# Un-normalised rows for three of the six layer norms: centred weights, and the inverse root applied at PSUM or through a diagonal product

## The chip, the cores and the metric

One Trainium2 chip, eight cores, one launch. The batch has two items; four cores share an item, and each of the four repeats the whole chain of layers for its item, except that it produces only its own 32 of the 128 output columns at the end. No core waits for another. The metric is the device time of the slowest core in microseconds; the median of three runs of the kernel before is 154.61 us (154.29 to 155.29).

## The reference, cut to what matters

Six residual layers follow one another on x of shape (2, 128, 128), with a context of 2048 rows. Every layer reads a layer norm of x and adds its result to x:

```python
def _layernorm(x, axis=-1, eps=1e-05):
    m = jnp.mean(x, axis=axis, keepdims=True)
    v = jnp.var(x, axis=axis, keepdims=True)
    return (x - m) / jnp.sqrt(v + eps)

x = x + cross_attention_1_head(ln(x), ctx, mask)            # "L0_xattn"
x = x + chunked_memory_read(ln(x), W_write, W_read, decay)  # "L0_attn"
x = x + mixture_top2_of_8(ln(x), w_gate, w_fc, w_proj)      # "L0_ffn", gelu
x = x + cross_attention_16_heads(ln(x), ctx, fside, mask)   # "L1_xattn"
x = x + causal_self_attention(ln(x), W_qkv, b_qkv)          # "L1_attn"
x = x + soft_mixture_16_experts(layer_norm_of(x))           # "L1_ffn"
```

The layer norm has no gain and no offset in front of the first five layers. With C = I - 1/128 (a matrix that subtracts the mean) and r = 1/sqrt(v + eps) for a row, ln(x) W = r (x C) W = r x (C W): the mean can be taken out of the weights, and r is a factor for a whole row that can be applied later.

## The kernel before

The rows of x (128 positions) lie on the 128 partitions, x0 to x5 one after another. Each engine has its own instruction list, written out by hand in the order in which it runs, and semaphores join them; there is no planner. `link` on VectorE waits for the instruction just issued, `step` does not.

**A layer norm** is `normalise(x, k)`: two statistics instructions and one addition on VectorE (L550 to L552), an inverse square root on GpSimd (`inverse_root`, L325), then the normalised rows xn on VectorE (L556). TensorE turns them (`transpose_rows`, L895, into PSUM bank 6), VectorE copies them back to `xt` (`keep_transpose`, L560), and only then do the products with the weights start.

**Memory read (x1 to x2).** TensorE multiplies W_write by W_read (L974), then makes two of four quarters of the values of the sixteen-head attention (`project_values`, L981, four chunks of 128 context rows each), then turns the rows, makes scores (L990) and values (L991). ScalarE copies `write_read`, two quarters of values, widens the second mask (L426, two halves) and then copies the memory's values to t0 (L428). VectorE has, beside this, the third bf16 part of the keys to make (`third_part`, L618, four pieces).

**Mixture (x2 to x3).** Router logits (L1000) and the hidden layer of all experts (L1001) from the turned rows; VectorE ranks the logits (L675 to L690) while ScalarE takes their exponential, loads the table for gelu and does gelu (L435). VectorE weighs the hidden values (L694), TensorE turns them (L1008), ScalarE and VectorE copy a half each (L438, L701), and eight passes on TensorE (L1012) give the output, added on VectorE at L704. The values' last two quarters stand in TensorE's list at x2 and in the middle of the mixture.

**Queries and heads (x3 on).** The queries come from one product (L1020), are scaled at L710 and split into three bf16 parts, spread over partitions on TensorE (L1030), and `scores(0)` is the first L1049. From there on each of sixteen heads runs the same loop on all engines.

**Keys through DRAM.** The three bf16 parts of the keys are written to DRAM by SyncE (L264) as VectorE and ScalarE finish them, and read back into another layout (L270, L272), in four groups of four heads and two tiles. A tile's load waits until all three parts of its half are saved; the first tile's third part is saved after `k_parts` has counted 2, the second tile's after 4.

**Self attention (x4 to x5).** After the heads, TensorE turns eight tiles of slot embeddings (L1134), ScalarE copies them in one instruction (L485), and TensorE turns the rows and makes queries, keys and values (L1140 to L1142).

`keep_busy` (L900) issues products of ones on TensorE whose results nobody reads, so many at each place as `BUSY` says.

Of the kernel before, what the change touches and what calls it, by code (L numbers as in the profile page):

```python
# [12 lines left out]
ALU = mybir.AluOpType  # L13
# [30 lines left out]
KEY_GROUPS = ((0, 1, 2, 3), (4, 5, 6, 7), (8, 9, 10, 11), (12, 13, 14, 15))  # L44
# [5 lines left out]
BUSY = {"loads": 8, "context": 6, "gates": 2, "queries' rows": 5, "query parts": 3, "first exponentials": 2,  # L50
        "soft mixture's rows": 5, "normalised heads": 2, "output's rows": 2, "self attention's rows": 4,
        "self attention's queries": 2, "self attention": 2, "self attention's weights": 2}
# [31 lines left out]
var_ready rstd_ready xn_ready xnt_psum xnt_ready  # L84
# [3 lines left out]
decay_exp decay_one decay_log rw_psum rw_ready v0_psum v0_ready st_psum sm_ready ro_psum  # L88
# [30 lines left out]
def build(nc, a, out, k_dram):  # L119
    with ExitStack() as ctx:  # L120
# [64 lines left out]
        write_read = sb("write_read", [128, 128])  # L185
# [6 lines left out]
        heads_sb = sb("heads_sb", [128, 2 * N])  # L192
        cols = sb("cols", [128, 96])
# [182 lines left out]
        def _(act):  # L376
# [42 lines left out]
            act.wait_ge(s["rw_psum"], 1)  # L419
            act.activation(write_read[:, :], ps[:, 5, 0:128], ACT.Copy).then_inc(s["rw_ready"], 1)  # L420
            copy_values(0)
            copy_values(1)
            act.wait_ge(s["mask1_in"], 16)
            for half in range(2):
                row = mask1[:, half * HALF:(half + 1) * HALF]
                act.activation(row, row.bitcast(I32), ACT.Copy, scale=-MASKED, bias=MASKED).then_inc(s["mask1_ready"], 1)  # L426
            act.wait_ge(s["v0_psum"], 1)
            act.activation(t0[:, :], ps[:, 7, 0:N], ACT.Copy).then_inc(s["v0_ready"], 1)  # L428
            copy_values(2)
# [3 lines left out]
            for k in range(2):  # L433
                at = slice(k * 256, (k + 1) * 256)
                act.activation(hid[:, at], ps[:, 4, at], ACT.Gelu).then_inc(s["gelu0_ready"], 1)  # L435
            copy_values(3)
            act.wait_ge(s["ht_psum"], 1)
            act.activation(hid_t[:, 0:2, :].rearrange("p k n -> p (k n)"), ps[:, 6, 0:256], ACT.Copy).then_inc(s["ht_first"], 1)  # L438

# [42 lines left out]

            act.wait_ge(s["se_psum"], 1)
# [4 lines left out]

            act.wait_ge(s["k2_psum"], 1)
# [44 lines left out]
        def _(dve):  # L534
# [13 lines left out]
            def normalise(xin, k, between=None):  # L548
# [3 lines left out]
                dve.tensor_scalar(ve[:, :], mv[:, 1:2], EPS, None, ALU.add).then_inc(s["var_ready"], 1)  # L552
                if between:
# [49 lines left out]
            dve.tensor_copy(folds[:, 129:385], ps[:, 7, 129:385]).then_inc(s["fold_ready"], 1)  # L603
            dve.wait_ge(s["decay_log"], 1)
# [47 lines left out]
            normalise(x[1], 1, lambda: third_part(0, 0))  # L652
# [3 lines left out]
            third_part(0, 1)  # L656
# [9 lines left out]
            link(dve.scalar_tensor_tensor(out=x[2], in0=ps[:, 6, 0:N], scalar=alpha, in1=xb[:, :], op0=ALU.mult, op1=ALU.add))  # L666


            normalise(x[2], 2, lambda: third_part(1, 1))
            embedding_statistics(0, 1)  # L670
            keep_transpose(2)
# [3 lines left out]
            link(dve.tensor_copy(l, ps[:, 7, 0:E0]))  # L675
# [12 lines left out]
            embedding_statistics(2)  # L688
            dve.wait_ge(s["router_exp"], 1)
            link(dve.scalar_tensor_tensor(out=wts, in0=rank, scalar=1.5, in1=ex, op0=ALU.is_lt, op1=ALU.mult))  # L690
            for k in range(2):
# [7 lines left out]
            embedding_statistics(3, 4)  # L699
# [4 lines left out]
            link(dve.scalar_tensor_tensor(out=x[3], in0=ps[:, 5, 0:N], scalar=pair, in1=x[2], op0=ALU.mult, op1=ALU.add))  # L704


            normalise(x[3], 3, lambda: embedding_statistics(5, 6, 7))
            keep_transpose(3)
# [9 lines left out]

            for t in range(8):
# [65 lines left out]
            link(dve.tensor_tensor(x[4], ps[:, 5, 0:N], xb[:, :], ALU.add))  # L785
# [554 lines left out]
```

## Time and profile before

| | |
|---|---|
| Median of the runs | 154.61 us |
| The profiled execution | 154.91 us |
| Its span, slowest core (7) | 153.0 us |
| Spans of the other cores | 150.3 to 151.8 us |
| TensorE busy | 138.0 us, 90% |
| VectorE busy | 110.5 us, 72% |
| ScalarE busy | 90.0 us, 59% |
| GpSimd busy | 55.8 us, 36% |

How to read it: the span runs from the first to the last instruction of a core; the execution's time is 1.9 us longer than the slowest span. A busy TensorE includes the products of ones and does not say that TensorE sets the time. The chain of waits follows, from the last instruction back, what each step waited for; the timeline shows the same stretch with all engines and with the idle time in front of an instruction in brackets.

### The profile page before, as it was taken

How to read it: one execution, taken by the hardware profiler on the slowest of the kernel's cores; microseconds unless marked ns; L12 is line 12 of the kernel's file. 1: busy time of each engine (PE TensorE's matmuls, PEld its weight loads, DVE VectorE, ACT ScalarE, POOL GpSimd, SP SyncE). 2: the span in 40 equal slices, each digit the busy share in tenths (PEclk: the TensorE clock that was granted, in tenths of full speed). 3: DMA queues.
4: the chain of work that ended last, by engine and by line, in shares of the span. 5: the costliest groups of instructions: out<-in, count | busy, mean ns of one | idle time of the engine just before them, and what ended most of it. 6: DMA issues, size and time to landing. Idle time of an engine off the chain costs nothing.

```text
span 153.0 us, 2912 instructions; the slowest of 8 cores (150.3 to 153.0 us)
## 1 busy us (share of the span) xinstructions
PE 138.0 (90%) x1098; PEld 95.7 (63%) x1098; DVE 110.5 (72%) x249; ACT 90.0 (59%) x148; POOL 55.8 (36%) x65
## 2 busy tenths in 40 slices
PE   7799998668968999799999999999998868999993
PEld 7693588465854775466666656666857656464552
DVE  0515687776467588999999999999555446989852
ACT  3805496924612776999898989898810312954440
POOL 4105000220013936576666667676793110000000
PEclk9999999955697559999999999999999999999999
DMA  5999999936388888999400000000995000000000
GB/s 138 244 281 335 298 327 352 360 94 178 95 160 174 146 173 208 375 318 312 163 0 4 0 0 6 0 2 4 214 219 120 0 0 0 0 0 4 0 2 9
DMA packets 5438, 20.32 MB, mean 133 GB/s; under 512 B 944, under 2 KB 1072, under 8 KB 4400
## 3 DMA queue, kind: packets, MB, share of 16 engines
q1 hardware_dynamic: 5424, 20.13, 46.9%
q8 instruction: 9, 0.15, 0.4%
q14 instruction: 5, 0.04, 0.1%
HBM read 18.54 MB, written 1.59 MB: 132 GB/s over the span
## 4 chain that ended last, share of the span: by engine, by line
PE 75%; DVE 8%; issue 8%; ACT 3%; DMA 2%; POOL 2%; POOLq 0%; DVEq 0%
PE ps L1068 20%; PE ps L1087 10%; PE ps L1049 6%; PE ps L1183 4%; PE ps L900 3%; PE ps L921 3%; PE ps L1030 3%; PE ps L955 2%; PE ps L981 2%; PE ps L926 2%; DMA start<-in_start 2%; PE ps L1192 2%; POOL rstd L325 2%; PE ps L1203 2%; PE ps L1160 1%
## 5 line engine op out<-in xcount | busy, mean ns | idle before, releaser
L363 POOL TENSOR_TENSOR weighted<-pc,g_t 128x512 f32<-128x512 f32 x30 | 37.8, 1283 | 20.1 <-ACT pc L458 20.1
L737 DVE CUSTOM_DVE_ANT_0 lg<-ps,mask 128x2048 f32<-128x2048 f32 x16 | 36.6, 2290 | 4.8 <-PE ps L1049 4.3
L1068 PEld LDWEIGHTS ps<-start,lg 128*128 128x128 f32 x256 | 28.7, 145 | 13.1 <-issue 7.5
L1068 PE MATMUL ps<-start,lg 128*128 128x128 f32 x256 | 35.9, 287 | 0.9 <-ACT lg L449 0.9
L449 ACT ACTIVATE lg<-lg,cols 128x2048 f32<-128x2048 f32 x16 | 32.1, 2004 | 7.8 <-DVE cols L737 7.7
L747 DVE TENSOR_TENSOR weighted<-ps,g_t 128x512 f32<-128x512 f32 x34 | 21.8, 683 | 1.7 <-PE ps L1068 1.7
L325 POOL TENSOR_TENSOR rstd<-ve,minus_half 128x1 f32<-128x1 f32 x6 | 4.1, 679 | 37.3 <-DVE ve L552 37.3
L900 PE MATMUL ps<-ones 128*128 128x128 f32 x90 | 16.5, 339 | 1.0 <-POOL ones L328 1.0
L1087 PE MATMUL ps<-weighted,v 128*32 128x256 f32 x256 | 16.7, 384 | 0.0
L458 ACT ACTIVATE pc<-ps 128x512 f32<-128x512 f32 x30 | 16.1, 583 | 0.5 <-PE ps L1068 0.5
L900 PEld LDWEIGHTS ps<-ones 128*128 128x128 f32 x90 | 15.0, 249 | 1.8 <-POOL ones L328 1.0
L1049 PE MATMUL ps<-keys_space,queries 56*128 56x512 bf16 x64 | 11.0, 426 | 0.4 <-DVE cols L737 0.4
L1087 PEld LDWEIGHTS ps<-weighted,v 128*32 128x32 f32 x256 | 6.9, 109 | 5.4 <-issue 2.0
L444 ACT ACTIVATE queries<-ps 128x512 bf16<-128x512 f32 (+2 forms) x5 | 2.5, 510 | 7.4 <-PE ps L1030 7.4
L895 PE MATMUL ps<-start,xn 128*128 128x128 f32 x6 | 2.3, 378 | 4.7 <-DVE xn L556 4.7
L519 ACT ACTIVATE weighted<-ps 128x256 f32<-128x256 f32 x8 | 3.1, 384 | 5.6 <-PE ps L1192 5.6
L981 PEld LDWEIGHTS ps<-second,context 128*128 128x128 f32 x32 | 5.6, 263 | 1.0 <-issue 1.0
L981 PE MATMUL ps<-second,context 128*128 128x128 f32 x32 | 5.8, 348 | 0.0
L409 ACT ACTIVATE lg<-lg,cols 128x512 f32<-128x512 f32 x4 | 3.2, 804 | 3.6 <-DVE cols L600 3.6
L1183 PE MATMUL ps<-context,lg 128*64 128x256 f32 x32 | 5.1, 395 | 0.0
L497 ACT ACTIVATE lg<-ps,cols 128x128 f32<-128x128 f32 x4 | 1.4, 366 | 6.3 <-DVE cols L812 6.3
L921 PE MATMUL ps<-context,t 128*128 128x512 f32 x8 | 5.0, 779 | 0.0
(238 smaller groups left out, 212.2 us busy)
## 6 DMA issues: line engine op xcount, KB each, us to landing
keys_space<-k_dram SPq DMA_DIRECT2D x24, 128.0 KB
early<-in_wu SPq DMA_DIRECT2D x1, 2048.0 KB, 9.4
context<-in_wg SPq DMA_DIRECT2D x1, 2048.0 KB, 16.8
keys_space<-in_bgu SPq DMA_DIRECT2D x2, 1024.0 KB, 10.7
k_dram<-saved SPq DMA_DIRECT2D x6, 256.0 KB, 5.5
context<-in_ctx_t SPq DMA_DIRECT2D x1, 1024.0 KB, 7.1
early<-in_mask SPq DMA_DIRECT2D x1, 1024.0 KB, 10.2
context<-in_ctx_r SPq DMA_DIRECT2D x1, 1024.0 KB, 14.1
```

The source lines that it names most:

```text
L363: pool.tensor_tensor(weights[i // 2 % 2][:, 4 * q:4 * q + 4, i % 2, :], pc[:, n % COPIES, :].rearrange("p (c n) -> p c n", c=4), g_t[:, 4 ...
L449: act.activation(ring[i % 3], ring[i % 3], ACT.Exp, bias=mn[:, i % 3:i % 3 + 1], scale=-1.0, accum_out=den1[:, i:i + 1]).then_inc(s["exp_r ...
L458: act.activation(pc[:, n % COPIES, :], ps[:, BANK[i, q], :], ACT.Copy).then_inc(s["pt_copied"], 1)
L737: dve.tensor_tensor_reduce(ring[i % 3], ps[:, 0:4, :].rearrange("p a n -> p (a n)"), mask1[:, :], 1.0, FAR, ALU.add, ALU.min, mn[:, i % 3: ...
L747: dve.tensor_tensor(weights[i // 2 % 2][:, 4 * q:4 * q + 4, i % 2, :], ps[:, BANK[i, q], :].rearrange("p (c n) -> p c n", c=4), g_t[:, 4 * ...
L900: mm(ps[:, bank, 0:128], ones[:, :], ones[:, :], start=True, stop=True)
L921: mm(ps[:, q, :], t0[:, :], ctx_t[:, q * 512:(q + 1) * 512], start=True, stop=True).then_inc(s["s0_psum"], 1)
L981: ins = mm(ps[:, q, n * 128:(n + 1) * 128], ctx_t[:, t:t + 128], w["wv1"], start=True, stop=True)
L1049: ins = mm(ps[:, 2 * tile + half, :], queries[rows, i, :], keys[rows, i, half * 512:(half + 1) * 512], start=True, stop=True)
L1068: ins = tp(ps[:, bank, n * 128:(n + 1) * 128], ring[i % 3][:, c * 128:(c + 1) * 128], ident)
L1087: ins = mm(ps[32 * j:32 * j + 32, VALUE_BANKS[g], 0:256], v[:, c, 32 * (i // 4):32 * (i // 4) + 32], weights[g % 2][:, c, :, :].rearrange( ...
L1183: ins = mm(ps[64 * j:64 * j + 64, bank + p % 2, 0:F1], slots_t[:, 2 * p + j, :], weight[:, 2 * p + j, :], start=True, stop=True)
```

## The change

`normalise` is kept for x0, x1 and x5. For x2, x3 and x4 the raw rows are turned as soon as x is there, and the statistics run beside it:

```diff
+            def transpose_raw(k):
+                pe.wait_ge(s["x_ready"], k - 1)
+                tp(ps[:, 6, 0:N], x[k], ident).then_inc(s["xnt_psum"], 1)
+            def row_statistics(xin):      # L550 to L552 alone
+            def root_on_diagonal(k):
+                dve.wait_ge(s["rstd_ready"], k + 1)
+                dve.tensor_scalar(diag, ident, rstd[:, :], None, ALU.mult).then_inc(s["diag_ready"], 1)
```

`centre` (identity less 1/128, one VectorE instruction after the first attention's scores) is multiplied on TensorE with four weights, and ScalarE copies each result over the weight:

```diff
+            mm(ps[:, 5, 128:128 + E0], centre, w["wgate_t"], ...)   # copied together with write_read
+            mm(ps[:, 4, :], centre, w["wfc_t"], ...)                # both right behind L974
...
+            mm(ps[:, 5, 0:128], centre, w["wq1"], ...)              # behind the mixture's hidden layer
...
-            keep_busy("normalised heads", 2)
+            mm(ps[:, 7, 0:384], centre, w["wqkv_t"], ...)           # after the heads
```

The root r is applied in three ways. In the mixture, as the scale of the instruction that copies the logits and of gelu:

```diff
-            link(dve.tensor_copy(l, ps[:, 7, 0:E0]))
+            dve.wait_ge(s["rstd_ready"], 3)
+            link(dve.tensor_scalar(l, ps[:, 7, 0:E0], rstd[:, :], None, ALU.mult))
-                act.activation(hid[:, at], ps[:, 4, at], ACT.Gelu)
+                act.activation(hid[:, at], ps[:, 4, at], ACT.Gelu, scale=rstd[:, :])
```

For the queries, and for the queries and keys of self attention, by a product with a diagonal matrix, which also turns the result; the product with the weights is made first and copied by ScalarE:

```diff
-            mm(ps[:, 5, 0:N], w["wq1"], xt, ...)
+            mm(ps[:, 7, 0:N], xt, w["wq1"], ...).then_inc(s["product_psum"], 1)
+            project_values(1)
+            pe.wait_ge(s["product_ready"], 1)
+            pe.wait_ge(s["diag_ready"], 1)
+            mm(ps[:, 5, 0:N], products[:, 0:128], diag, ...).then_inc(s["q1_psum"], 1)
...
+            mm(ps[:, 7, 0:256], xt, w["wqkv_t"][:, 0:256], ...).then_inc(s["product_psum"], 1)
             mm(ps[:, 3, 0:N], xt, w["wqkv_t"][:, 256:384], ...).then_inc(s["v2_psum"], 1)
+            keep_busy("self attention's products", 0)
+            mm(ps[:, 7, 0:N], products[:, 0:128], diag, ...).then_inc(s["q2_psum"], 1)
+            mm(ps[:, 5, 0:N], products[:, 128:256], diag, ...).then_inc(s["k2_psum"], 1)
```

The values of self attention take r in the instruction that adds their bias. The turned rows of x2, x3 and x4 are copied by ScalarE (`copy_rows`) instead of VectorE; for x4 this copy stands behind the copy of the slot embeddings (L485) in ScalarE's list.

Work is moved with it. `project_values` now takes a number of chunks, and the sixteen chunks stand as 4 in front of the turned rows of x1, then 1, 1, 2 (behind the memory's last product), 1 (behind the turned rows of x2), 3, 2 (behind the mixture's last product), 1 and 1 (around the queries' product). Before they stood as 8, 4 and 4. On VectorE the four `third_part` pieces are later:

```diff
-            normalise(x[1], 1, lambda: third_part(0, 0))
+            normalise(x[1], 1)
...                                  # after keep_transpose(1):
-            third_part(0, 1)
+            third_part(0, 0)
...                                  # in front of x2:
-            third_part(1, 0)
+            third_part(0, 1)
-            normalise(x[2], 2, lambda: third_part(1, 1))
...                                  # third_part(1, 0) in front of L694, third_part(1, 1) in front of L701
```

The widening of the second mask is split: the first half after `copy_rows(2)` and a quarter of values, the second half after ScalarE's copy of the turned hidden values (L438). The embedding statistics move back, the last four behind the split of the queries. ScalarE's last `copy_values` and its reload of the exponential's table stand behind the copy of the queries' product; the wait for the last values moves from `scores(0)` to the first spreading of queries. The keys' groups become

```diff
-KEY_GROUPS = ((0, 1, 2, 3), (4, 5, 6, 7), (8, 9, 10, 11), (12, 13, 14, 15))
+KEY_GROUPS = ((0, 1), (2, 3, 4, 5), (6, 7, 8, 9, 10), (11, 12, 13, 14, 15))
```

and in `BUSY` the entries "queries' rows" (5), "normalised heads" (2), "self attention's rows" (4) and "self attention's queries" (2) go, "gates" falls from 2 to 1, and "self attention's products" (2) is new.

## Rows read from the trace of the kernel before

**Rows 1.** The page: busy time, then granted TensorE clock in 40 slices

```profile
PE 138.0 (90%) x1098; PEld 95.7 (63%) x1098; DVE 110.5 (72%) x249; ACT 90.0 (59%) x148; POOL 55.8 (36%) x65
PEclk9999999955697559999999999999999999999999
```

**Rows 2.** Chain of waits, x1 to the first scores: start us, us, what

```profile
28.83 1.89 ACT mask L426 x2
...
31.77 0.36 DVE x L666
...
42.34 0.36 DVE x L704
...
45.73 0.36 DVE t L710
...
48.16 0.97 PE ps L1049 x4
```

**Rows 3.** Timeline of the memory read: start us, us, engine, line, what

```profile
27.23 0.68 DVE L618 TENSOR_TENSOR saved<-early,saved 128x512 bf16<-128x512 f32 x1
27.39 0.95 POOL L325 TENSOR_TENSOR rstd<-ve,minus_half 128x1 f32<-128x1 f32 x1 [11.79 <-DVE ve L552]
...
29.14 0.29 DVE L560 COPY xnt<-ps 128x128 f32<-128x128 f32 x1 [0.22 <-PE ps L895]
...
30.50 0.69 DVE L618 TENSOR_TENSOR saved<-early,saved 128x512 bf16<-128x512 f32 x1
30.62 0.27 ACT L428 ACTIVATE t<-ps 128x128 f32<-128x128 f32 x1
```

**Rows 4.** Timeline of the mixture

```profile
32.93 0.93 POOL L325 TENSOR_TENSOR rstd<-ve,minus_half 128x1 f32<-128x1 f32 x1 [4.59 <-DVE ve L552]
...
35.79 0.17 DVE L675 COPY router<-ps 128x8 f32<-128x8 f32 x1 [0.69 <-PE ps L1000]
...
36.68 1.28 ACT L435 ACT_TABLE_LOAD   x1
...
37.45 1.92 PE L981 MATMUL ps<-second,context 128*128 128x128 f32 x8
...
37.97 0.66 ACT L435 ACTIVATE lg<-ps 128x256 f32<-128x256 f32 x2
...
38.46 0.76 DVE L694 TENSOR_TENSOR lg<-lg,router 128x256 f32<-128x256 f32 x2 [0.61 <-ACT lg L435]
...
40.68 0.38 ACT L438 ACTIVATE lg<-ps 128x256 f32<-128x256 f32 x1 [0.68 <-PE ps L1008]
...
41.12 1.18 PE L1012 MATMUL ps<-second,lg 128*128 128x128 f32 x8
```

**Rows 5.** Timeline of the queries

```profile
43.50 0.55 POOL L325 TENSOR_TENSOR rstd<-ve,minus_half 128x1 f32<-128x1 f32 x1 [9.64 <-DVE ve L552]
...
47.58 0.28 ACT L444 ACTIVATE queries<-ps 128x128 bf16<-128x128 f32 x1 [5.00 <-PE ps L1030]
```

**Rows 6.** Timeline of the DMA queue's issues; landing times of transfers of k_dram

```profile
35.48 0.55 SPq L264 DMA_DIRECT2D k_dram<-saved  x1
38.98 1.81 SPq L270 DMA_DIRECT2D keys_space<-k_dram  x3
...
DMA to landing us min/median/max: 2.8/5.5/9.4
```

**Rows 7.** Timeline of the self attention

```profile
118.36 1.21 ACT L485 ACTIVATE se_t<-ps,cols 128x1024 f32<-128x1024 f32 x1 [3.52 <-PE ps L1134]
...
120.29 0.49 PE L1140 MATMUL ps<-xnt,third 128*128 128x128 f32 x2
```

**Rows 8.** Stretches: us, busy PE, PEld, DVE, ACT, POOL, PEclk, DMA share, GB/s

```profile
28.80:30.90 2.10, 1.02 (x5) 0.64 (x5) 1.81 (x6) 2.08 (x4) 0.00 (x0) 0.96 0.81 303
...
48.00:57.80 9.80, 9.80 (x67) 6.66 (x65) 6.36 (x13) 6.42 (x9) 6.29 (x3) 0.50 0.84 166
...
127.20:153.00 25.80, 22.84 (x202) 13.79 (x202) 18.83 (x49) 11.81 (x31) 0.00 (x0) 1.00 0.01 2
```

More of the change, by code:

```diff
@@ L43 @@
 PAIRS_OF_HEADS = HEADS // 2
-KEY_GROUPS = ((0, 1, 2, 3), (4, 5, 6, 7), (8, 9, 10, 11), (12, 13, 14, 15))
+KEY_GROUPS = ((0, 1), (2, 3, 4, 5), (6, 7, 8, 9, 10), (11, 12, 13, 14, 15))
 QUERY_GROUPS = ((0,), (1, 2, 3), (4, 5, 6, 7), (8, 9, 10, 11), (12, 13, 14, 15))
 QUERY_BANKS = (3, 4, 5, 6, 7)
-BUSY = {"loads": 8, "context": 6, "gates": 2, "queries' rows": 5, "query parts": 3, "first exponentials": 2,
-        "soft mixture's rows": 5, "normalised heads": 2, "output's rows": 2, "self attention's rows": 4,
-        "self attention's queries": 2, "self attention": 2, "self attention's weights": 2}
+BUSY = {"loads": 8, "context": 6, "gates": 1, "query parts": 3, "first exponentials": 2,
+        "soft mixture's rows": 5, "output's rows": 2, "self attention's products": 2,
+        "self attention": 2, "self attention's weights": 2}
 P0_BANKS = (4, 5, 7, 4)
@@ L192, in build @@
         heads_sb = sb("heads_sb", [128, 2 * N])
+        centre, diag, products = wob[:, :], xn[:, :], heads_sb[:, :]
         cols = sb("cols", [128, 96])
@@ L698, in _ @@
             step(dve.reciprocal(pair, pair))
-            embedding_statistics(3, 4)
+            third_part(1, 1)
             dve.wait_ge(s["ht_psum"], 2)
@@ L717, in _ @@
             link(dve.tensor_tensor(xb[:, :], x[3], w["wo1_b_rows"], ALU.add))
+            embedding_statistics(4, 5, 6, 7)
+            dve.wait_ge(s["dve_chain"], chain[0])
             for t in range(8):
@@ L1122, in _ @@
             gather_heads(PAIRS_OF_HEADS - 1)
-            keep_busy("normalised heads", 2)
+            mm(ps[:, 7, 0:384], centre, w["wqkv_t"], start=True, stop=True).then_inc(s["weights_psum"], 1)
             pe.wait_ge(s["at_ready"], 1)
@@ L1135, in _ @@
             ins.then_inc(s["se_psum"], 1)
-            keep_busy("self attention's rows", 3)
-            transpose_rows(4)
-            keep_busy("self attention's queries", 0)
+            transpose_raw(4)
             pe.wait_ge(s["xnt_ready"], 5)
-            mm(ps[:, 7, 0:N], w["wqkv_t"][:, 0:128], xt, start=True, stop=True).then_inc(s["q2_psum"], 1)
-            mm(ps[:, 5, 0:N], w["wqkv_t"][:, 128:256], xt, start=True, stop=True).then_inc(s["k2_psum"], 1)
+            pe.wait_ge(s["weights_ready"], 4)
+            mm(ps[:, 7, 0:256], xt, w["wqkv_t"][:, 0:256], start=True, stop=True).then_inc(s["product_psum"], 1)
             mm(ps[:, 3, 0:N], xt, w["wqkv_t"][:, 256:384], start=True, stop=True).then_inc(s["v2_psum"], 1)
+            keep_busy("self attention's products", 0)
+            pe.wait_ge(s["product_ready"], 2)
+            pe.wait_ge(s["diag_ready"], 2)
+            mm(ps[:, 7, 0:N], products[:, 0:128], diag, start=True, stop=True).then_inc(s["q2_psum"], 1)
+            mm(ps[:, 5, 0:N], products[:, 128:256], diag, start=True, stop=True).then_inc(s["k2_psum"], 1)
             pe.wait_ge(s["q2_ready"], 1)
```

129 lines of the change are left out of this document (85 added, 44 removed).

## The prediction, as put on record

> **What bounds the kernel now.** I read the busy shares first: TensorE is busy 90% of the span, but that includes the products of ones, so the share alone decides nothing [rows 1]. The chain of waits came next. Between the first attention and the heads it changes engine almost at every step, one short instruction after another: x2 is added at 31.77 us, x3 at 42.34, the queries are scaled at 45.73 and the first scores start at 48.16 [rows 2]. That is latency, not throughput. Through the heads the chain stays on TensorE, and the change touches nothing there. The third view was the timeline of each of these stages, to see what an instruction waits for, and the fourth the stretches with the granted clock. TensorE runs at its lower level (0.50, 1.2 GHz) for some 10 us around the mixture and again for the first heads, where 48.0 to 57.8 is at 0.50 throughout [rows 1, 8]. It fell the first time after a stretch in which TensorE was busy 1.02 of 2.10 us [rows 8].
>
> **Step 1, memory read, x1 to x2.** The normalisation stays. What goes is company. The inverse root takes 0.95 us beside a `third_part` piece [rows 3] and 0.55 where no such piece runs beside it [rows 5]: 0.39 us shorter. The two widenings (1.89 us in the chain [rows 2]) no longer stand in front of the copy of the memory's values (30.62 [rows 3]), so this copy stops being what x2 waits for. The new cover is VectorE: from the copy of the turned rows at 29.14 to the end of the last piece at 30.50 + 0.69 = 31.19 is 2.05 us [rows 3], and the same four instructions stand in the new list. With the copy 0.39 earlier, at 28.75, x2 can't start before 30.80, against 31.77. Between 0.39 and 0.97 gained; I take 0.9, since that list is the later of the two. The two centring products behind L974 (the hidden weights' is two passes of 512 columns, about 0.9 us) cost nothing: four of eight chunks leave the same place, eight passes, which take 1.92 us at the lower level [rows 4] and half of that here. Their copies (0.27 and 0.6 us on ScalarE) end before the turned rows of x1 are there, and the `centre` instruction falls in an idle VectorE.
>
> **Step 2, mixture, x2 to x3.** Call T the end of x2 (32.13 before). Before: root from T + 0.80 for 0.93, logits at T + 3.66, gelu at T + 5.84, x3 at T + 10.2 [rows 2, 4]. After: the root ends at T + 0.80 + 0.55 = T + 1.35, beside it the raw rows are turned (0.5), copied on ScalarE (0.27, the price of such a copy in [rows 3]), and the router's product made (0.6), with one chunk in between (two passes, 0.48 at 0.24 each, from 1.92 for eight [rows 4]): logits at T + 1.65. From logits to gelu is exponential and table load, 37.97 - 35.79 = 2.18 us [rows 4], and the first widening ends 0.1 later than the exponential could start: gelu at T + 3.95, 1.9 us sooner. From gelu to the weighted hidden values is 39.22 - 37.97 = 1.25 [rows 4]: T + 5.2. What is late next depends on the clock. At the upper level VectorE is: two small instructions and the last `third_part` piece (0.69) stand in front of its copy (0.4, as ScalarE's of this size [rows 4]), which ends at T + 6.6, and half of eight passes (1.18 [rows 4]) puts x3 at T + 7.3, 2.9 gained. At the lower level TensorE is: transposition 0.5, chunk 0.5, router 0.6, hidden 1.9, centring 0.5, three chunks 1.4, one filler 0.2 and 0.4 left of the two chunks in front give T + 6.0 for the turning of the hidden values, and with a copy behind it and eight passes at 0.24 x3 comes at T + 8.9, 1.3 gained. If the clock only falls in the new idle gap (TensorE has nothing from about T + 3.2 to T + 4.8 when fast), eight slow passes from T + 6.0 give T + 8.1, 2.1 gained. I take 2.1, the middle one: the gap is 1.6 us long and resembles the stretch after which the clock fell in [rows 8].
>
> **Step 3, queries, x3 to the scaled queries.** Before 45.73 - 42.70 = 3.03 us [rows 2]. After, fast: turned rows 0.4, copy to 0.72, product 0.5 (one of this shape took 0.49 [rows 7]), copy to 1.55, and the diagonal needs the root (0.8 + 0.55 = 1.36) and 0.35 more, 1.7; the second product then 0.5: 2.28, 0.75 gained. Slow, with two chunks (1.0 us) still running in front of the turning and every product 0.3 longer: 3.35, 0.3 lost. I take 0.2 gained, between the two. The moved table load is covered: copy of values and load end about 3.7 us after x3, and the queries are first copied 47.58 - 45.73 = 1.85 us after the scaling [rows 5], at about 4.1. ScalarE had the load done within 1.28 us and the next instruction followed at 37.97, 0.01 us behind it [rows 4]. The Trainium skill, "ScalarE: Activation LUTs", section "What ACT_TABLE_LOAD costs", has a drain on top, some 2.66 us for a switch; by that the queries would be copied about 1 us late, and the sum would be about 1 us longer. The row decides here.
>
> **Step 4, heads.** Embedding statistics (four, 0.95 us) now stand between the split queries and the first masked scores on VectorE; it would be free 3.7 us after the scaling, and the scores come 2.4 + 1.15 = 3.55 after it: 0 to 0.2. How long the lower clock lasts into the heads is open, up to 0.7 either way. I take 0.
>
> **Step 5, self attention.** Here time is lost. The row copy of x4 stands behind the embedding copy, which ends at 118.36 + 1.21 = 119.57 [rows 7]. Then copy 0.27, product of 256 columns 0.7, copy of it 0.38 (256 columns took 0.38 [rows 4]), each with 0.04 in between: the queries' product starts at 121.03 instead of 120.29 [rows 7], and all behind it too: 0.74 lost. It can't be below 0, and the clock is its upper bound (below). The centring of 384 columns takes the place of four passes of ones and ends before the heads' rows are normalised: 0.
>
> **Sum.** 154.91 (the profiled execution) - 0.9 - 2.1 - 0.2 + 0.7 = 152.4. That execution lies 0.3 above the median of 154.61, so 152.2 is my time. All fast: -0.97 - 2.9 - 0.75 - 0.7 + 0.7 = -4.6, 150.0 with the same 0.3; all slow: -0.4 - 1.3 + 0.3 + 0.9 + 0.7 = +0.2, 154.8.
>
> **Rivals.** (a) **The clock falls in self attention.** Its fillers fall from eight passes and four to four, and TensorE has nothing from 0.9 to 2.1 us behind x4 and little until the scores. For it: the clock fell at 1.02 busy of 2.10 [rows 8]. Against: with its fillers it held the upper level there, and through the soft mixture behind it, where TensorE is busy 22.8 of 25.8 us [rows 8]. A slow stretch that begins in self attention reaches into that mixture, where about 0.9 of each us is TensorE work, of which a good third to 0.4 would show as delay. For 7 us slow, of which 5 there, it is 2.3 us with the slower products of self attention, 154.5; for 10 us, as from 48.0 to 57.8 [rows 8], about 4 us, 156.2: slower by over 1% from 4.0 us on. The Trainium skill, "TensorE: Matmul & The Clock Gate", section "What's actually happening", says that "the default state is throttled, and activity releases the throttle"; by that rule, taking fillers out is what costs, and the slices of [rows 1] agree so far. Chance 0.22, of which 0.12 ends slower by over 1%.
> (b) **Keys come late.** The fourth `third_part` piece ends at T + 6.2 instead of T + 1.3, and the second tile's save and load hang on it. Before, the save was issued at 35.48 and the load could start at 38.98 [rows 6]; the shortest landing is 2.8 [rows 6], which I take for a save with nothing beside it. Then load (2.4 of issues, about 1.4 to land): 6.6 us behind the piece, 44.0 us, where the scores would start at about 45.4. If the save takes the 5.5 us of its median landing [rows 6], keys are there at 46.7, 1.3 later: 153.5. The smaller first group speaks against it. Chance 0.12.
> (c) **Nothing gained.** Raw turning saves the root, but chunks in TensorE's list and `third_part` pieces in VectorE's take its place, everything runs slow, and step 5 takes the rest: 154.6. For it: the all-slow sum. Chance 0.13.
>
> **How the numbers follow.** Forecast 0.5, own range 150.0 to 153.6; rivals 0.22, 0.12, 0.13; 0.03 for the rest. A measurement of this kernel tells about 1% from no change, that is 153.1 and 156.2. Faster: most of the forecast and a little of (b), and of those executions where all is fast: 0.53. Same: (c), most of (b), (a) with a short slow stretch, the forecast's upper end: 0.34. Slower: (a) with a long one: 0.13. The range takes in the fast sum less little and the slow sum and the short case of (a): 150.4 to 155.4.
>
> **What would show it.** Step 1: root of x1 at 0.55 and x2 about 0.9 us sooner. Step 2: gelu about 4 us behind x2, and whether L1012's eight passes take 1.2 or 1.9. Step 3: from x3 to the scaled queries under 3 us. Step 5: ScalarE's row copy right behind its 1.21 us copy, and self attention 0.7 longer. Clock: a lower level after the heads where there was none. Keys: SyncE's load as what ends the wait of the first scores. The prediction is wrong if TensorE stays fast through the mixture (then below 151), or if the soft mixture runs at the lower level (then 154 and more).

## The result, and the profile after

The changed kernel takes **152.47 us** at the median (151.62 to 153.83, six runs), the kernel before 155.06 beside it (154.29 to 162.61, six runs). The ratio is 0.985, 95% interval 0.980 to 0.989: 1.5% faster, some 2.4 us. The profiled executions say 152.73 against 154.91, 2.2 less. Here and below some executions had a whole die slowed; ratios and stage times leave these out, so a median can lie above what its ratio says.

The page of the changed kernel, busy time and granted clock in 40 slices, and the view of its cores (span, mean granted clock):

```profile
PE 134.8 (90%) x1086; PEld 92.8 (62%) x1086; DVE 109.8 (73%) x246; ACT 92.5 (62%) x156; POOL 55.1 (37%) x65
...
PEclk9999999999598699999999999999999996999999
```

```profile
core 0: 149.8 us, clock 0.966
...
core 4: 149.1 us, clock 0.958
```

Against [rows 1] two things stand out. The trough of the clock, seven slices wide before (digits 5, 5, 6, 9, 7, 5, 5), is shorter now (5, 9, 8, 6), and there is a new digit 6 at slice 34, behind the heads, where before there were only nines. The stages show what each is worth. Stages are read from core 0 of the changed kernel, the slowest, and from core 7 of the kernel before; on both of them the product ahead of x1 starts at the same time, 25.70 us.

| from, to | before | after | change | forecast |
|---|---|---|---|---|
| start of x1 to start of x2 | 5.55 | 4.51 | -1.0 | -0.9 |
| x2 to x3 | 10.57 | 7.72 | -2.85 | -2.1 |
| x3 to the scaled queries | 3.39 | 3.09 | -0.3 | -0.2 |
| scaled queries to first masked scores | 3.55 | 3.55 | 0 | 0 to 0.2 |
| first masked scores to x4 | 68.20 | 67.08 | -1.1 | 0 |
| x4 to x5 | 6.76 | 7.42 | +0.7 | +0.7 |
| x5 to the output | 26.46 | 28.05 | +1.6 | 0, rival (a) |

Together -3.0, and the spans differ by 3.2 (149.8 against 153.0). The times differ by 2.2 only, since what lies around the span grew from 1.9 to 2.9 us; it was anything from 1.9 to 2.8 in the kernels below, and I take it for scatter.

**Memory read and mixture.** Timeline of the changed kernel (start us, us, engine, line, what, in brackets the idle time before and what ended it):

```profile
27.40 0.57 POOL L329 TENSOR_TENSOR rstd<-ve,minus_half 128x1 f32<-128x1 f32 x1 [11.44 <-DVE ve L576]
...
29.87 0.28 ACT L429 ACTIVATE t<-ps 128x128 f32<-128x128 f32 x1 [0.85 <-PE ps L1048]
...
30.74 0.34 DVE L700 SCALAR_TENSOR_TENSOR x<-ps,cols,xb 128x128 f32<-128x128 f32 x1
...
31.50 0.28 ACT L433 ACTIVATE xnt<-ps 128x128 f32<-128x128 f32 x1 [1.35 <-PE ps L943]
...
31.89 0.55 POOL L329 TENSOR_TENSOR rstd<-ve,minus_half 128x1 f32<-128x1 f32 x1 [3.92 <-DVE ve L576]
...
32.55 0.23 DVE L711 TENSOR_SCALAR router<-ps,rstd 128x8 f32<-128x8 f32 x1 [0.34 <-POOL rstd L329]
...
33.50 1.28 ACT L448 ACT_TABLE_LOAD   x1
...
34.79 0.84 ACT L448 ACTIVATE lg<-ps,rstd 128x256 f32<-128x256 f32 x2
...
35.78 0.80 PE L1069 MATMUL ps<-start,lg 128*128 128x128 f32 x4 [1.48 <-DVE lg L730]
...
36.69 1.73 PE L1074 MATMUL ps<-second,lg 128*128 128x128 f32 x8
...
38.46 0.35 DVE L740 SCALAR_TENSOR_TENSOR x<-ps,router,x 128x128 f32<-128x128 f32 x1 [1.18 <-PE ps L1074]
```

The root is down to 0.57 and 0.55 from 0.95 and 0.93 [rows 3, 4], now that no `third_part` piece stands beside it. The copy of the memory's values starts when its product is there (29.87) and no longer behind two widenings (30.62 [rows 3]). In the mixture the raw rows are turned and copied (31.50) while the root is still to come; what ends the wait of the logits at 32.55 is the root. The row at 35.78 shows the 1.48 us of idle TensorE that was forecast; on this core the clock went down 1.7 us behind it, at 37.5, in the middle of the eight passes of L1074 (1.73 us against 1.18 in [rows 4]).

**Queries and first scores**, the same view:

```profile
41.55 0.35 DVE L749 TENSOR_SCALAR t<-ps,third 128x128 f32<-128x128 f32 x1 [1.05 <-PE ps L1086]
...
41.73 1.28 ACT L459 ACT_TABLE_LOAD   x1
...
43.39 0.28 ACT L463 ACTIVATE queries<-ps 128x128 bf16<-128x128 f32 x1 [0.17 <-PE ps L1096]
...
43.93 0.11 PEld L1113 LDWEIGHTS ps<-keys_space,queries 56*128 56x128 bf16 x4 [0.25 <-DMA keys_space<-k_dram]
...
45.10 2.28 DVE L778 CUSTOM_DVE_ANT_0 lg<-ps,mask 128x2048 f32<-128x2048 f32 x1
```

The moved table load is over at 43.01, before the queries can be copied at 43.39. The first scores are released by the transfer of the keys, 0.25 us late: queries and keys now arrive together.

**Self attention**, the same view:

```profile
113.06 1.20 ACT L506 ACTIVATE se_t<-ps,cols 128x1024 f32<-128x1024 f32 x1 [1.88 <-PE ps L1199]
...
114.16 0.27 ACT L433 ACTIVATE xnt<-ps 128x128 f32<-128x128 f32 x1
...
115.22 0.38 ACT L512 ACTIVATE heads_sb<-ps 128x256 f32<-128x256 f32 x1 [0.79 <-PE ps L1204]
115.24 0.61 PE L948 MATMUL ps<-ones 128*128 128x128 f32 x4
115.69 0.46 PE L1209 MATMUL ps<-xn,heads_sb 128*128 128x128 f32 x2
```

The row copy starts at 114.16, directly behind the 1.20 us embedding copy, and the queries' product at 115.69. From x4 (112.18) that is 3.51 us; it was 120.29 - 117.48 = 2.81 before.

**The clock.** Stretches of the changed kernel, core 0 (us, busy PE, PEld, DVE, ACT, POOL, granted clock, DMA share, GB/s): the three in which the clock was down, and 5.9 us ahead of the third:

```profile
37.50:40.90 3.40, 3.40 (x15) 3.05 (x15) 1.66 (x7) 0.57 (x3) 0.55 (x1) 0.50 0.29 77
47.80:51.20 3.40, 3.38 (x16) 2.55 (x13) 2.76 (x3) 2.63 (x4) 3.40 (x2) 0.50 0.71 171
...
117.00:122.90 5.90, 3.78 (x26) 3.08 (x27) 2.73 (x12) 0.49 (x2) 0.55 (x1) 1.00 0.00 0
122.90:126.30 3.40, 3.40 (x17) 3.39 (x16) 0.95 (x3) 1.08 (x7) 0.00 (x0) 0.50 0.00 0
```

In the heads 3.4 us are at 0.50, where it was 9.8 and more before [rows 8]; cores 1 and 3 had 3.4 us as well, the other five 6.8. Behind x5 the clock fell at 122.9 on core 0, and on cores 2, 3 and 7 in the same place. The same two stretches, counted from x5, of core 4 of the changed kernel and then of core 7 of the kernel before:

```profile
118.00:123.90 5.90, 3.79 (x27) 3.09 (x28) 2.77 (x12) 0.49 (x2) 0.55 (x1) 1.00 0.00 0
123.90:127.30 3.40, 3.40 (x22) 2.39 (x21) 2.44 (x5) 1.71 (x9) 0.00 (x0) 1.00 0.00 0
```

```profile
121.60:127.50 5.90, 3.78 (x26) 3.08 (x27) 2.70 (x12) 0.49 (x2) 0.55 (x1) 1.00 0.00 0
127.50:130.90 3.40, 3.40 (x21) 2.38 (x21) 2.44 (x5) 1.65 (x9) 0.00 (x0) 1.00 0.00 0
```

TensorE did 3.78 or 3.79 of 5.90 us in all three, and only in the first did the clock fall. The diff can't explain that by itself, and several of the experiments are about it.

### The profile page after: what moved, and what is told of

Its sections match the earlier page's. It is cut to its first block, busy times and chain, and to the rows that moved or that the text cites. A ratio compares the mean times of both kernels' runs of the same rounds, so it can differ in the third digit from the quotient of the medians.

```text
span 149.8 us, 2904 instructions; the slowest of 8 cores (146.6 to 149.8 us)
## 1 busy us (share of the span) xinstructions
PE 134.8 (90%) x1086; PEld 92.8 (62%) x1086; DVE 109.8 (73%) x246; ACT 92.5 (62%) x156; POOL 55.1 (37%) x65
## 4 chain that ended last, share of the span: by engine, by line
PE 70%; DVE 12%; issue 9%; ACT 3%; DMA 2%; POOL 1%; POOLq 0%; DVEq 0%
PE ps L1132 19%; PE ps L1151 11%; PE ps L1113 5%; PE ps L1251 4%; DVE lg L778 4%; PE ps L969 3%; PE ps L1003 2%; PE ps L1228 2%; PE ps L974 2%; DMA start<-in_start 2%; PE ps L948 2%; PE ps L1260 2%; PE ps L1034 2%; PE ps L1271 2%; PE ps L1302 1%
## 5 line engine op out<-in xcount | busy, mean ns | idle before, releaser
L1132 PEld LDWEIGHTS ps<-start,lg 128*128 128x128 f32 x256 | 28.1, 144 | 13.2 <-issue 6.6
L329 POOL TENSOR_TENSOR rstd<-ve,minus_half 128x1 f32<-128x1 f32 x6 | 3.3, 555 | 34.5 <-DVE ve L576 34.5
L948 PE MATMUL ps<-ones 128*128 128x128 f32 x66 | 12.8, 353 | 1.0 <-POOL ones L332 1.0
L948 PEld LDWEIGHTS ps<-ones 128*128 128x128 f32 x66 | 11.6, 261 | 1.7 <-POOL ones L332 1.0
L1113 PE MATMUL ps<-keys_space,queries 56*128 56x512 bf16 x64 | 9.9, 390 | 1.7 <-DVE cols L778 1.7
L391 ACT ACTIVATE early<-early,cols 128x512 f32<-128x512 int32 x3 | 1.9, 712 | 5.0 <-DMA early<-in_mask 5.0
L889 DVE SCALAR_TENSOR_TENSOR weighted<-ps,cols,keys_space 128x256 f32<-128x256 f32 x8 | 3.9, 484 | 1.4 <-PE ps L1251 1.1
```

What stands on the lines that cost most here:

```text
L948: mm(ps[:, bank, 0:128], ones[:, :], ones[:, :], start=True, stop=True)
L1113: ins = mm(ps[:, 2 * tile + half, :], queries[rows, i, :], keys[rows, i, half * 512:(half + 1) * 512], start=True, stop=True)
L1132: ins = tp(ps[:, bank, n * 128:(n + 1) * 128], ring[i % 3][:, c * 128:(c + 1) * 128], ident)
```

## Experiments

Names of stages are as in the table.

### The clock behind x5: e1_mixture_filler, e2_before_filler

```
-        "soft mixture's rows": 5,
+        "soft mixture's rows": 9,
```

Eight more passes of ones on TensorE in the idle stretch between x5 and its turned rows, in the changed kernel (e1) and in the kernel before (e2).

> The changed kernel with 9 instead of 5 products of ones in front of the turned rows of x5 (eight more passes, 0.9 us, all inside the 1.3 us in which TensorE waits there), nothing else. Theory: part of what the change won is given back behind self attention, because the granted clock falls to 0.50 from 122.9 to 126.3 us on four cores, and it falls after the idle stretch in front of x5's rows. Then the clock stays at 1.00 after the heads on all cores, the first sixteen passes of the soft mixture take 2.0 us instead of 3.6, and the time falls by 1.0 to 1.8 us. Rival: the clock falls because self attention's own fillers were taken out; then it still falls, and the time stays within 0.5 us. Second rival: the fall costs nothing because ScalarE and VectorE set the pace there; then the clock holds and the time stays the same all the same.

Measured: ratio to the kernel before 0.970 [0.961, 0.980], by runs of 150.5 and 150.8. No core went to 0.50 behind x5. Core 0, the stretches that answer to those above:

```profile
117.20:123.10 5.90, 4.68 (x35) 3.98 (x36) 2.75 (x12) 0.49 (x2) 0.55 (x1) 1.00 0.00 0
123.10:126.50 3.40, 3.40 (x22) 2.38 (x21) 2.44 (x5) 1.70 (x9) 0.00 (x0) 1.00 0.00 0
```

The eight passes stand in the stretch (TensorE does 4.68 us of it where it did 3.78), and the level stays at 1.00. From x5 to the output it is some 26.4 again (28.05 after) on the six cores whose last stage can be read. A fall costs 1.6 us where it happens. That these passes prevent it needs cores that would have fallen without them; which these are is told under e9.

> The kernel before the change with the same four more products of ones in front of x5's rows. Theory: in the profiled execution of the kernel before the clock stayed at 1.00 after the heads, so the filler has little to mend: the time stays within 0.7 us. Rival: the kernel before loses its clock there in other executions too, only not in the profiled one; then it gains as much as the changed kernel, 1.0 to 1.8 us, and the clock is no part of what the change gave back.

Measured: 1.001 [0.994, 1.008], x5 to the output 26.45 as without it. Filler costs nothing here that the interval shows, and it gives nothing.

### Embedding copy behind the rows: e3_rows_first

```
             act.activation(w["wqkv_t"], ps[:, 7, 0:384], ACT.Copy)...
-            act.activation(se_t[:, :], ..., ACT.Identity, scale=sg, bias=sbias)
             copy_rows(4)
...
             act.activation(t1[:, :], ps[:, 5, 0:N], ACT.Identity, ...)...
+            act.activation(se_t[:, :], ..., ACT.Identity, scale=sg, bias=sbias)
```

> The changed kernel with one instruction of ScalarE moved: the copy of the turned slot embeddings (1.20 us) stands behind the copy of self attention's keys instead of in front of the copy of x4's turned rows. Theory: in the changed kernel x4 to x5 takes 7.4 us against 6.8 before, because the row copy waits for the embedding copy. Then the rows are copied about 0.9 us behind x4, the queries' product ends 1.0 us sooner, and x4 to x5 is 6.3 to 6.5 us; the time falls by 0.9 to 1.1 us unless the clock falls elsewhere. Rival: the root and the diagonal set the time, then x4 to x5 falls by no more than 0.3 us. Second rival: the copy in its new place holds up the exponential of the scores, and the gain is half of that.

Measured: 0.977 [0.969, 0.985], median 151.43. x4 to x5 is 6.44 on every core, 0.98 less than 7.42: the delay in self attention was this copy's place in ScalarE's list and nothing else. Timeline, core 0:

```profile
112.79 0.28 ACT L433 ACTIVATE xnt<-ps 128x128 f32<-128x128 f32 x1 [1.98 <-PE ps L943]
...
115.31 1.20 ACT L513 ACTIVATE se_t<-ps,cols 128x1024 f32<-128x1024 f32 x1
```

The row copy starts 0.98 us behind x4 (111.81) instead of 1.98. The clock still fell behind x5, on cores 0, 2, 3 and 6. Cores 3 and 7 have x5 at the same time, 118.50. The stretch up to the fall and the one behind it, core 3, then core 7:

```profile
117.50:122.50 5.00, 3.35 (x27) 2.85 (x26) 2.59 (x10) 0.00 (x0) 0.55 (x1) 1.00 0.00 0
122.50:125.90 3.40, 3.40 (x13) 2.37 (x12) 2.08 (x3) 1.73 (x9) 0.00 (x0) 0.53 0.00 0
```

```profile
117.50:122.50 5.00, 3.36 (x27) 2.85 (x26) 2.59 (x10) 0.00 (x0) 0.55 (x1) 1.00 0.00 0
122.50:125.90 3.40, 3.38 (x20) 2.12 (x19) 2.98 (x5) 2.32 (x10) 0.00 (x0) 1.00 0.00 0
```

Equal instructions at equal times behind x5, one core falls and one holds; their spans are 148.7 and 147.0. They are not equal earlier: in the heads the lower level ended at 51.0 on core 3 and at 52.2 on core 7.

### Self attention as before: e9_self_attention_back

```
-            row_statistics(x[4])
-            root_on_diagonal(4)
+            normalise(x[4], 4)
+            keep_transpose(4)
...
-            transpose_raw(4)
+            keep_busy("self attention's rows", 3)
+            transpose_rows(4)
...
-            keep_busy("self attention's products", 0)
...
-            mm(ps[:, 7, 0:N], products[:, 0:128], diag, ...)
-            mm(ps[:, 5, 0:N], products[:, 128:256], diag, ...)
```

> The changed kernel with self attention wholly as before the change: x4 normalised, rows copied by VectorE, one product each, fillers restored, no centring of its weights. Theory: this part of the change loses 0.67 us (x4 to x5 7.42 against 6.75), so without it x4 to x5 is 6.75 and the time falls by 0.5 to 0.8 us. Whether the clock falls behind x5 hangs on the idle stretch in front of x5's rows, which is the same: it still falls on some cores. Rival: the fillers that the change took out of self attention are why the clock falls; then it holds on all cores and the time falls by 1.5 us or more.

Measured: 0.977 [0.971, 0.984], median 151.68. x4 to x5 6.75, as before. With all fillers of before restored the clock fell nevertheless, on cores 2, 3, 5 and 6 between 121.2 and 126.2. So the fillers that the change took out are not the cause of the fall, and rival (a) had the wrong reason. For self attention the change costs 0.7 us.

**On which cores it falls.** Take on each core the time from the end of the lower level in the heads to x5. In the ten kernels without the filler of e1, 80 cores, the clock fell behind x5 on exactly the 34 cores on which this time was 67.32 to 68.53 us, each time 3.15 to 4.36 us behind x5. On the other 46 it was 65.51 to 67.30, or 68.87, and none fell. In the changed kernel it is 68.4, 67.5, 68.2 and 67.4 on cores 0, 2, 3 and 7, which fell, and 68.9, 66.7, 66.4 and 66.4 on the others. In the kernel before it is 65.8 to 66.8 on all eight. In e3 it is 67.5 on core 3 and 66.2 on core 7. The code of the kernel before can fall there too: in e12 below, which differs from it in the groups of keys alone, the time is 68.0 on core 7:

```profile
120.10:126.40 6.30, 4.19 (x30) 3.49 (x31) 2.89 (x12) 0.49 (x2) 0.55 (x1) 1.00 0.00 0
126.40:129.80 3.40, 3.40 (x15) 2.88 (x14) 1.56 (x3) 1.50 (x8) 0.00 (x0) 0.50 0.00 0
```

With the filler five cores lie in the range in which all fell without it: core 0 of e1 (67.4), cores 1 and 3 of e2 (67.8 and 67.9), cores 0 and 7 of e10 (67.5 and 67.4). None of them went to 0.50. That is what shows that the filler holds the clock; the other 27 cores with filler say nothing of it. No kernel was made to move this time alone.

### The gap in the mixture: e4_gates_filler

```
-        "gates": 1,
+        "gates": 7,
```

Twelve more passes in the 1.48 us gap ahead of the hidden values' turning.

> The changed kernel with 7 instead of 1 products of ones behind the mixture's hidden layer (twelve more passes, 1.3 us, in a gap of 1.5 us in which TensorE waits for the weighted hidden values). Theory: the granted clock falls near 37 us because of this gap, and the eight passes of the mixture's last product take 1.7 us instead of 1.2. Then the clock holds through the mixture and the queries on most cores, x3 and the queries come 0.3 to 0.8 us sooner, but the first scores already wait for the keys, so the time falls by no more than 0.7 us. Rival: the clock falls later instead, in the spreading of the queries, for as long as before, and the time stays within 0.3 us. Rival: the added passes delay the turning of the hidden values where the clock is low, and it gets slower by up to 0.5 us.

Measured: 0.982 [0.977, 0.987], median 152.55. The clock held through the mixture on every core, x2 to x3 7.36 and x3 to the scaled queries 2.68 (7.72 and 3.09 on core 0 after), 0.8 sooner. Cores 2 and 7 of the changed kernel had held there already, with the same two times. All of it is given back: the first scores now wait for the keys. Weight load of the first scores, core 7:

```profile
43.79 0.11 PEld L1113 LDWEIGHTS ps<-keys_space,queries 56*128 56x128 bf16 x4 [1.13 <-DMA keys_space<-k_dram]
```

1.13 us idle for the transfer, and scaled queries to first masked scores took 3.8 to 5.0 instead of 3.55. The time is that of the changed kernel.

### One part undone at a time: e5, e6, e7

e5 normalises x2 ahead of its turning again, and leaves the rest:

```
-            row_statistics(x[2])
-            embedding_statistics(0, 1)
+            normalise(x[2], 2, lambda: embedding_statistics(0, 1))
...
-            transpose_raw(2)
+            transpose_rows(2)
```

> The changed kernel with the mixture's rows normalised first: x2 goes through statistics, root and normalised rows before TensorE turns them, and the root is no scale of the logits and of gelu; chunks, key parts, centred weights (harmless on rows of mean zero) and fillers stay as changed. Theory: most of the 2.8 us by which x2 to x3 got shorter is the raw turning, since logits to x3 is a chain of fixed length. Then x2 to x3 is 9.0 to 9.7 us instead of 7.4 to 7.9, and the scores come 1.3 to 1.9 us later. Rival: the moved chunks and key parts made the gain (TensorE was what x3 waited for); then x2 to x3 stays under 8.4 us.

Measured: 0.992 [0.986, 0.999], median 154.42, x2 to x3 8.8 to 10.0 over the cores, against 7.35 to 8.07 in the changed kernel. Where the clock held through the stage in both it is 8.80 against 7.35, 1.45 us for the raw rows of x2; between the slowest of each it is 2.0. By the two ratios (0.992 and 0.985) it is some 1.2 us in the time, half of the whole gain, though their intervals overlap. The other half of the stage's 2.85 us is moved work and clock together: core 5 of the kernel before, where the lower level covered 3.4 us of the mixture and not 6.8 or more, took 9.28 and not 10.57. Timeline of core 3, where it is 10.0:

```profile
31.22 0.55 POOL L329 TENSOR_TENSOR rstd<-ve,minus_half 128x1 f32<-128x1 f32 x1 [3.92 <-DVE ve L576]
31.80 0.35 DVE L589 TENSOR_SCALAR xn<-x,mv,rstd 128x128 f32<-128x128 f32 x1 [0.27 <-POOL rstd L329]
32.57 0.28 ACT L433 ACTIVATE xnt<-ps 128x128 f32<-128x128 f32 x1 [3.09 <-PE ps L937]
```

x2 starts at 30.06 there; the turned rows are copied 2.51 us behind it, in the changed kernel 0.76.

e6 does the same for x3, with one product for the queries instead of two:

```
-            row_statistics(x[3])
-            embedding_statistics(2, 3)
-            root_on_diagonal(3)
+            normalise(x[3], 3, lambda: embedding_statistics(2, 3))
...
-            mm(ps[:, 7, 0:N], xt, w["wq1"], ...)
+            mm(ps[:, 5, 0:N], w["wq1"], xt, ...)
```

> The changed kernel with the queries as before: x3 is normalised, turned and multiplied once, with no diagonal product. Theory: raw turning saves the root and the normalising (0.9 us) but adds a copy and a product (0.8 us), so it is worth little here: x3 to the scaled queries goes from 2.7 to 3.2 us to 3.0 to 3.4 us, and the keys, which the first scores wait for, hide part of this; the time stays within 0.5 us. Rival: the diagonal form is worth the 0.75 us that it gives at the upper clock, and the time rises by that.

Measured: 0.988 [0.975, 1.000], median 153.44. x3 to the scaled queries: 3.37 where the clock is up and 3.83 where it is down, against 2.67 and 3.09 in the changed kernel. So turning x3 raw gives 0.7 us in the stage, as the rival had it. In the time the interval can't tell 0.5 us from none.

e7 puts the `third_part` pieces back to where they were:

```
-            normalise(x[1], 1)
+            normalise(x[1], 1, lambda: third_part(0, 0))
...
             row_statistics(x[2])
+            third_part(1, 1)
```

> The changed kernel with the four pieces of the keys' third part where they stood before: the first beside the root of x1, the last beside the root of x2. Theory: x1 to x2 is longer by 0.4 to 0.5 us (the root takes 0.95 instead of 0.56, and x2's list on VectorE is as long), the logits are 0.4 later for the same reason, and in exchange the mixture's last product loses a piece in front of its copy (0.3 to 0.7 us back), and the keys are there about 4 us sooner, so that the scores no longer wait for them. x1 to x3 changes by 0.2 to 0.6 us, the time by less than 0.7 us either way. Rival: the pieces' new places are a main part of the gain; then it is slower by more than 1 us.

Inconclusive in time: too few of its runs could be compared for a ratio; the lowest was 151.96. The trace says x1 to x2 4.87 (+0.4), and the root beside a piece is long again, here x2's on core 6:

```profile
31.78 0.68 DVE L652 TENSOR_TENSOR saved<-early,saved 128x512 bf16<-128x512 f32 x1
31.94 0.93 POOL L329 TENSOR_TENSOR rstd<-ve,minus_half 128x1 f32<-128x1 f32 x1 [3.92 <-DVE ve L576]
```

In return the keys were there before the queries: the first scores on that core wait for no transfer.

### Sizes of the key groups: e8_key_groups_back, e12_before_key_groups

```
-KEY_GROUPS = ((0, 1), (2, 3, 4, 5), (6, 7, 8, 9, 10), (11, 12, 13, 14, 15))
+KEY_GROUPS = ((0, 1, 2, 3), (4, 5, 6, 7), (8, 9, 10, 11), (12, 13, 14, 15))
```

e8 is this edit on the changed kernel, e12 the reverse of it on the kernel before.

> The changed kernel with four groups of four heads in the keys' loads again. Theory: the first scores of the changed kernel already wait for the keys by 0 to 0.3 us; with 448 KB instead of 224 KB behind the last save the first group lands 1.0 to 1.6 us later, the first scores come that much later, 0.8 to 1.5 us of it in the time. Rival: the loads are held by their issue (0.6 us each) and latency, not by their bytes; then the first scores move by less than 0.3 us and the time stays.

Measured: 0.998 [0.993, 1.003], median 155.06: **no gain is left that can be told from none**. Weight load of the first scores, and the masking behind it, core 0:

```profile
45.71 0.13 PEld L1113 LDWEIGHTS ps<-keys_space,queries 56*128 56x128 bf16 x4 [3.39 <-DMA keys_space<-k_dram]
...
46.90 2.29 DVE L778 CUSTOM_DVE_ANT_0 lg<-ps,mask 128x2048 f32<-128x2048 f32 x1 [3.08 <-PE ps L1113]
```

The queries were scaled at 40.18 on this core, and the scores waited 3.39 us for the keys of four heads. Scaled queries to first masked scores took 4.6 to 6.7 over the cores, 1.0 to 3.2 more than 3.55. The clock also fell behind x5 on seven cores, where it was four in the changed kernel.

> The kernel before with the changed groups of keys (2, 4, 5 and 5 heads). Theory: the groups only matter once the scores come early; before, the keys were there some 4 us ahead of the first scores, so the scaled queries to the first masked scores stays at 3.4 to 3.6 us and the time within 0.5 us. Rival: the first scores waited for keys before too, then it gets faster by 0.5 us or more and part of the change's gain is the groups' alone.

Measured: 0.997 [0.991, 1.003], no change; in the kernel before the queries come last, and keys that come earlier wait for them. The groups bring nothing alone, and without them the rest brings nothing.

### What beats both: e10_filler_and_rows, e11_all_three

e10 is the changed kernel with the edits of e1 and e3; e11 adds that of e4.

> The changed kernel with both: the four more products of ones in front of x5's rows, and self attention's row copy in front of the copy of the slot embeddings. Theory: the two add up. x4 to x5 6.44, and no fall of the clock behind x5, so x5 to the end is 26.4 on all cores: 1.0 us and, on the cores where it fell, 1.7 us less than the changed kernel. The time is 149.5 to 151.0, 0.965 to 0.972 of the kernel before. Rival: the clock finds another gap in self attention, which is now shorter but has no more fillers; then 0.977 as with the row copy alone.

> As the last, and with the six more products of ones in the mixture. Theory: x2 to x3 is 7.36 and x3 to the queries 2.68 on all cores, but the first scores then wait for the keys (the last third part ends at the same time as before), and the lower clock covers the first heads for 7 to 10 us instead of twice 3.4: within 0.4 us of the last, either way. Rival: a clock that holds through the mixture is worth its 0.8 us; then 0.5 us or more below the last.

Measured: e10 0.968 [0.960, 0.976], e11 0.970 [0.963, 0.977]. The runs behind them were at 149.5, 149.9 and 151.6 for e10, and 150.1, 150.2 and 151.7 for e11. x4 to x5 is 6.44 in both, and the clock holds behind x5 on all cores of e11 and on six of e10; the last stage of the other two can't be read. Core 0 of e3 and core 0 of e10, which differ in the filler alone and both have 67.5 us from the end of the lower level in the heads to x5, from 0.95 us ahead of x5 on:

```profile
117.30:122.40 5.10, 3.46 (x27) 2.95 (x27) 2.59 (x10) 0.00 (x0) 0.55 (x1) 1.00 0.00 0
122.40:125.80 3.40, 3.40 (x11) 2.37 (x11) 2.14 (x4) 1.83 (x9) 0.00 (x0) 0.50 0.00 0
```

```profile
117.70:122.80 5.10, 4.35 (x35) 3.84 (x35) 2.59 (x10) 0.00 (x0) 0.55 (x1) 1.00 0.00 0
122.80:126.20 3.40, 3.38 (x19) 2.13 (x19) 3.13 (x5) 2.46 (x10) 0.00 (x0) 1.00 0.00 0
```

In e11 no core lies between 67.32 and 68.53, so that its clock holds behind x5 is no test of the filler.

By the quotient of the two ratios e10 takes 1.7% less than the changed kernel, some 2.6 us: 1.0 is the order of two copies (e3), and the fall behind x5 accounts for up to 1.6. The filler in the mixture adds nothing to it, as e4 alone didn't.

## Why the prediction was right, and where it was not

The time of 152.2 and the sum of -2.5 were met: 152.47, and -2.2 in the profiled executions. (By its own terms the time is 152.1: 154.91 less 2.5 and less 0.3.) But three of the terms were off, by -0.75, -1.1 and +1.6, and nearly cancelled. That the total came out so close is luck.

**Step 1 held.** -0.9 forecast, -1.0 measured. The root took 0.57, the copy left its place behind the widenings, and x2 (30.74) came 0.06 ahead of the bound of 30.80: the last `third_part` piece starts at 30.13 and x2 starts 0.61 behind it, so VectorE's list is the cover, as stated. Where the clock was up in both kernels the gain was 0.74 (5.24 to 4.51). The Trainium skill, "SBUF — State Buffer", section "SBUF: two separate sides", says that a VectorE operation with two inputs in SBUF and a GpSimd operation that reads it exclude each other for the whole instruction. The lines of e7 agree in direction: the root takes 0.93 us where it takes 0.55 alone, with the VectorE piece still running for its first 0.52.

**Step 2, mechanism right, the term mis-sized.** -2.1 forecast, -2.85 measured. The chain was met closely: with T the end of x2 (31.08), logits at T + 1.47 (forecast T + 1.65), gelu at T + 3.71 (T + 3.95), x3 at T + 7.4 (T + 7.3 at the fast end). I took the middle of three sums, in which the clock falls in the idle gap and all eight passes are slow. It did fall behind the gap, but 1.7 us later, and so only the last passes were slow. What I mis-sized was when the fall comes: I charged it from the gap on. e4 shows what is left of it there, 0.36 in the mixture.

**Step 3 held,** -0.2 against -0.3, and e6 shows that turning x3 raw, with the diagonal, is worth 0.7 in the stage: the 0.75 of the fast case. The table load was covered, and the next table user followed it at once: in the mixture the load starts at 33.50, takes 1.28 and gelu starts at 34.79. The Trainium skill, "ScalarE: Activation LUTs", section "What ACT_TABLE_LOAD costs", has a drain of some 1.38 us on top. Here it isn't to be seen, and the measurement decides.

**Step 4, the term mis-sized.** 0 forecast, -1.1 measured. I left open how long the lower clock lasts into the heads and bounded it by 0.7 either way. It lasted 3.4 us on this core instead of 10, which was worth 1.1. The cores of one kernel show the price: in e4 the stage took 68.2 us on the three cores that had the lower level for 10.2 us and 67.1 to 67.5 on the five that had it for 6.8. Why it lasts less long in the changed kernel was not tested alone.

**Step 5 held,** +0.74 against +0.66, and by its cause: e3 took the embedding copy out of the way and gave 0.98 back, e9 undid the whole part and gave 0.67.

**Rival (a) came true in half, with another cause.** A fall of the clock behind x5 had the chance 0.22 and no place in the sum. It came on four of eight cores, for 3.4 us, and cost 1.6. I had it begin in self attention for want of the fillers taken out there. e9 has these fillers and falls too. It begins 3.2 to 4.4 us behind x5, and e1, e2 and e10 show that it hangs on the thin stretch just ahead of the soft mixture: with eight passes more in it five cores held that lie where all others fell. The Trainium skill, "TensorE: Matmul & The Clock Gate", section "What's actually happening", says that "the default state is throttled, and activity releases the throttle". By that rule filler there pays; core 0 of e3, which fell, and core 0 of e10, which held with the filler, agree with it.

**Why the kernel before fell there on no core**, with TensorE as busy as in the changed one, does not hang on its fillers or on its code behind x4: e9 has both and falls, and so does core 7 of e12. Its lower level in the heads ended 65.8 to 66.8 us ahead of x5 on all eight cores, outside the range in which cores fell; the change made the lower level shorter and spread this time to 66.4 to 68.9, and four cores came into the range. The same section of the Trainium skill says that the monitor of the clock runs free of the kernel. The traces agree as far as they go: the fall comes 3.25 to 4.33 us behind x5 on the four cores, and not at one instruction. What stays open is a test in which this time is moved by itself.

**Rival (b)** was nearer than its chance of 0.12. The save was issued at 36.98 and the load at 39.83, 2.85 us as forecast, and the keys ended the wait of the first scores by 0.25 us. The smaller first group, which I named in one sentence as what speaks against it, decides: without it no gain is left (e8), and alone it gives none (e12). A sentence of that weight should have had its own term: 1.0 to 3.2 us in the stage.

**Rival (c)** fell: e5 alone shows 1.45 us in the stage from turning the rows of x2 raw.

## What to carry to other kernels

Where a chain of short instructions runs through a normalisation, turn the raw rows while the root is being made and apply the root where PSUM is copied; then look at once at what arrives second, since here the keys did, and the size of their first group decided over the whole gain. Count the place in the copying engine's list as part of the price: one 1.2 us copy standing ahead of a 0.28 us copy on the path cost 1.0 us, and moving it was free. Fill a thin stretch of TensorE that stands ahead of a dense one even where the clock has held so far: it cost nothing that could be measured here, and a shift of 1 to 2 us between an earlier change of level and this stretch went with the fall of four cores.

## What the runs showed of the hardware

- A granted clock that held behind x5 on eight cores of the kernel before fell on four of the changed kernel's with TensorE equally busy. Over ten kernels it fell on exactly the 34 of 80 cores whose lower level in the heads had ended 67.32 to 68.53 us ahead of x5. One fall cost 1.6 to 1.7 us of a span.
- On core 0 of the changed kernel the clock went down in the middle of dense work, 1.7 us behind the idle gap in the mixture and 0.3 us into the sixteen passes behind x5, which then took 3.57 us instead of 2.05.
- A one-column GpSimd operation takes 0.55 us alone and 0.93 to 0.95 beside a two-input VectorE operation of 0.68.
